# Tile 1's first attention in tile 1's own thread, feed-forward layers in two PSUM banks, instruction order made anew

**Profile.** The page is one execution under the profiler, slowest core; times in us unless marked ns, Lnnn a source line. Parts: engine busy times, 40 slices in busy tenths (PEclk is TensorE's granted clock), DMA queues, the critical chain, the costliest instruction groups (busy, mean ns, idle before and its releaser), DMA issues.

```text
span 164.4 us, 4090 instructions; the slowest of 8 cores (162.1 to 164.4 us)
## 1 busy us (share of the span) xinstructions
PE 138.7 (84%) x1489; PEld 93.0 (57%) x1489; DVE 105.5 (64%) x340; ACT 73.9 (45%) x163; POOL 65.5 (40%) x175
## 2 busy tenths in 40 slices
PE   0149998388999999999999987999976887999993
PEld 0028535154567666687875555866653635666671
DVE  1872997738897679965485767995234595443542
ACT  4314707033559635546845224576641426563020
POOL 7684390104474952323032020689762115311311
PEclk9999999755999999999999999999999999999999
DMA  4989445100000000001900000000000000000000
GB/s 114 107 255 375 158 121 140 64 0 2 4 2 0 4 4 2 0 4 29 191 8 4 0 2 0 4 0 6 2 4 0 0 0 0 4 0 4 0 16 16
DMA packets 3939, 6.76 MB, mean 41 GB/s; under 512 B 1032, under 2 KB 2960, under 8 KB 3728
## 3 DMA queue, kind: packets, MB, share of 16 engines
q1 hardware_dynamic: 3488, 6.04, 13.5%
q10 hardware_dynamic: 432, 0.46, 1.9%
HBM read 5.59 MB, written 0.92 MB: 40 GB/s over the span
## 4 chain that ended last, share of the span: by engine, by line
PE 71%; DVE 13%; DMA 5%; issue 5%; ACT 3%; POOL 1%; SPq 1%; POOLq 0%; DVEq 0%
PE ps L601 9%; PE ps L577 8%; PE ps L549 7%; PE ps L516 7%; PE ps L640 6%; DMA W<-weights_dram 5%; PE ps L569 5%; DVE mx L1051 5%; PE ps L775 3%; PE ps L683 2%; PE ps L691 2%; PE ps L571 2%; PE ps L619 2%; PE ps L487 2%; PE ps L611 1%
## 5 line engine op out<-in xcount | busy, mean ns | idle before, releaser
L893 ACT ACTIVATE probs<-ps 128x512 f32<-128x512 f32 (+1 forms) x64 | 34.2, 570 | 20.6 <-PE ps L577 20.0
L516 PE MATMUL ps<-K,Q 128*128 128x512 bf16 (+2 forms) x80 | 23.2, 341 | 2.4 <-issue 0.9
L321 POOL TENSOR_TENSOR roots<-mv,power 128x1 f32<-128x1 f32 x14 | 8.4, 597 | 41.9 <-DVE mv L994 41.8
L577 PE MATMUL ps<-Q,K 128*128 128x128 bf16 x240 | 23.2, 219 | 0.7 <-DVE Q L1061 0.6
L1049 DVE CUSTOM_DVE_ANT_0 junk<-ps,maskq_add 128x512 bf16<-128x512 f32 x32 | 21.1, 688 | 3.7 <-PE ps L516 3.1
L577 PEld LDWEIGHTS ps<-Q,K 128*128 128x128 bf16 x240 | 18.1, 98 | 7.8 <-ACT probs L893 0.9
L1051 DVE TENSOR_REDUCE mx<-ps 128x1 f32<-128x512 f32 (+2 forms) x32 | 18.4, 615 | 3.3 <-PE ps L516 3.2
L450 POOL TENSOR_TENSOR mx<-mx 128x4 f32<-128x4 f32 x20 | 4.1, 205 | 35.6 <-DVE mx L1051 23.7
L549 PE MATMUL ps<-idle 128*128 128x512 bf16 x64 | 17.6, 380 | 0.6 <-ACT probs L893 0.6
L601 PE MATMUL ps<-probs,V 128*32 128x128 f32 x480 | 16.6, 276 | 0.0
L844 ACT COPY hT<-ps 128x128 f32<-128x128 f32 x14 | 3.7, 267 | 23.5 <-PE ps L469 23.5
(11 more groups left out here) (206 smaller groups left out, 275.5 us busy)
## 6 DMA issues: line engine op xcount, KB each, us to landing
W<-weights_dram SPq DMA_DIRECT2D x2, 512.0 KB, 10.3
W<-weights_dram SPq DMA_DIRECT2D x1, 896.0 KB, 11.1
k_store<-ctx_parts SPq DMA_DIRECT2D x6, 128.0 KB
rows<-rows_dram SPq DMA_DIRECT2D x1, 516.5 KB, 11.7
K<-k_store SPq DMA_DIRECT2D x2, 192.0 KB
K<-k_store SPq DMA_DIRECT2D x3, 128.0 KB, 6.3
K<-k_store SPq DMA_DIRECT2D x1, 384.0 KB, 5.3
cT<-ctxT_dram ACTq DMA_DIRECT2D x1, 256.0 KB, 3.6
```

Of the source, the lines that this page charges most:

```text
L321: G.tensor_tensor(roots[:, t, 0:1], mv[:, t, 2:3], power[:, 0:1], ALU.pow).then_inc(sem(f"root_ready{t}"), 1)
L516: ins = mm(dst[:, i * keys:(i + 1) * keys], Q[p][:, a, tile_of(t)], K[p][:, b, 0:keys], start=p != 2, stop=True, skip_group_check=True)
L577: ins = mm(dst[:, at:at + P], K[p][:, b, tile_of(kt)], Q[p][:, a, tile_of(t)], start=p == 3 and kt == 0, stop=True, skip_group_check=True)
L893: A.activation(probs[:, n % PROBS, 0:width_of(n)], bank(EB[n % 2])[:, 0:width_of(n)], ACT.Exp, scale=SCALE[FOURS[q][0]]).then_inc(sem("pro ...
```

**Timings so far.**

| what | value |
|---|---|
| time, 3 runs | median 167.51 us, 166.61 to 180.92 |
| the profiled execution: its own time | 166.44 us |
| the profiled execution: span of the slowest core | 164.4 us, mean granted TensorE clock 0.967 |
| busy on that core | TensorE 138.7 us (84%), VectorE 105.5 (64%), ScalarE 73.9 (45%), GpSimd 65.5 (40%) |
| chain that ended last, by engine | PE 71%, DVE 13%, DMA 5%, issue 5%, ACT 3% |

**Task.**

```python
x = x + linear_attn(ln(x))        # p=0: causal, 16 heads of 8, phi = elu + 1, num / (den + eps)
x = x + cross_attn(ln(x), ctx)    # p=1: 16 heads of 8, 512 keys, masked softmax
x = x + top2_of_8_experts(ln(x))  # "moe"
x = x + window_attn(ln(x))        # p=2: 16 heads of 8, causal, window of 128
q = ln(x); qe = ln1(q + differential_attn(q, ctx))   # p=3: 8 heads of 16, 512 keys
x = x + ln2(qe + relu(qe @ ffn_w1 + b1) @ ffn_w2 + b2)
h = gelu(rmsnorm(ln(x)) @ ternary(w_up))             # "last": 128 -> 512
x = x + rmsnorm(h) @ ternary(w_down)                 # 512 -> 128
```

**Modification.** On TensorE and VectorE tile 1's part of the linear attention leaves tile 0's thread and becomes `first_stage_of_tile1`, the beginning of thread B; the semaphores of the scores and masked scores are split by tile. The first layer of each feed-forward pair writes half its hidden columns to C[t] and half to OUT[t], and signals each half. ScalarE then keeps two of the four ReLU blocks and VectorE the other two; each half of the GELU waits for its own half of the product; the second layer's result goes to C[t] and the sum of squares to OUT[t]. The order strings of all four engines are new. TensorE's has 69 steps of I where it had 64, and the other counts that differ do so because of the moved steps and a ReLU step that VectorE gains in each thread.

```diff
 ORDER = {
     "tensor":
-        "AAKKAKAKAAAAAAAAAAAAAAABAAABAAABXXAXXXBXBXNXEEXBXEENXXEEXVXBEBNEXXEBXEXEXNEXVEEXXAEEXVXXNVEAXEEANXEAXEEXVXAENA"
...
+        "AAAKKAAKKAABAAAAABABABBBABAABAABXXXAXBXXBNXXEEBBBXEXEXNXVXEXBXEXENXEEXENXEXEVXEXENXEXEVVANXAEEAXEAEXXEEVAXAEXN"
...
     "vector":
-        "PABPPAPBPPPPPKAAAAPKPAPAAAAAAAAPAPPPPPAPAPPPBABXXBXXXXNXXXXNXXBXXNXXXXNXXXXXNXXKAXNXAXAXXANAAAXXAANAAAXXAXNXBX"
...
+        "PPPPPPABPABPPPPPAAAPAPPKPAPKABAABPBABBAPAPPPBABXXBXXXXNBXXXXXNXXXXXNXXXXNXXNXXAXNXAXKAXXAAXNAXAAXANAAAXXAXXNBX"
...
     "scalar":
-        "PPAAKKAAAAKKAKKKKAKBAAABKAAKBBPEEEEEEEBPEEEEBEEEEEAEEAEEEAEEAEEAEEAEAAEEEAAAEABEBEEEEEBEEABABAABBBAABBBEBEEEEE"
...
+        "AAPAPAAAKKAKKAKAKBKAKAKBKABKAPBEEBEEEEEEEEEBEEEEEAEAEEEAEEAEAEEEEAEKAAEEAAEAEABBEEEEBEEEEBPAABAAAABBBBBEBEEEEB"
...
-                        pe.wait_ge(sem("first_probs"), 8)
+                        pe.wait_ge(sem("first_probs1"), 4)
...
             def wide(name, t):
 
                 for n in range(FC):
-                    ins = mm(bank(C[t])[:, n * P:(n + 1) * P], w(name, n * P, P), hT[:, tile_of(t)], start=True, stop=True)
-                ins.then_inc(sem(f"{name}_out{t}"), 1)
+                    ins = mm(bank((C, OUT)[n // 2][t])[:, n * P:(n + 1) * P], w(name, n * P, P), hT[:, tile_of(t)], start=True, stop=True)
+                    if n % 2:
+                        ins.then_inc(sem(f"{name}_out{t}"), 1)
...
                 yield
+                pe.wait_ge(sem(f"ffn_kept{t}"), 2)
                 for n in range(FC):
-                    pe.wait_ge(sem(f"ffn_kept{t}"), n + 1)
-                    ins = mm(bank(OUT[t])[:, 0:D], hidden[:, t, n, :], w("ffn2", n * D, D), start=n == 0, stop=n == FC - 1)
+                    if n >= 2:
+                        pe.wait_ge(sem(f"ffn_kept_dve{t}"), n - 1)
+                    ins = mm(bank(C[t])[:, 0:D], hidden[:, t, n, :], w("ffn2", n * D, D), start=n == 0, stop=n == FC - 1)
                 ins.then_inc(sem(f"ffn_out{t}"), 1)
                 yield
...
 
                 pe.wait_ge(sem(f"gelu_done{t}"), 1)
-                narrow("down", t, "down_out", "gelu_done")
+                for n in range(FC):
+                    if n == 2:
+                        pe.wait_ge(sem(f"gelu_done{t}"), 2)
+                    ins = mm(bank(C[t])[:, 0:D], hidden[:, t, n, :], w("down", n * D, D), start=n == 0, stop=n == FC - 1)
+                ins.then_inc(sem(f"down_out{t}"), 1)
                 yield
                 for n in range(FC):
                     pe.wait_ge(sem(f"squared{t}"), n // 2 + 1)
-                    ins = mm(bank(C[t])[:, 0:1], squares[:, t, n, :], ones[:, 0:1], start=n == 0, stop=n == FC - 1)
+                    ins = mm(bank(OUT[t])[:, 0:1], squares[:, t, n, :], ones[:, 0:1], start=n == 0, stop=n == FC - 1)
                 ins.then_inc(sem(f"squares_out{t}"), 1)
                 yield
...
-                scores(0)
+                first_scores(0)
                 yield
                 pe.wait_ge(sem("kTM_ready"), 1)
                 mm(bank(C[1]), kTM[:], V[0][:, 0].rearrange("p h e -> p (h e)"), start=True, stop=True).then_inc(sem("kv_proj"), 1)
                 c1_free[0] = True
                 yield
-                scores(1)
-                yield
-                for m in range(2, 6):
-                    if m < 4:
-                        scores(m)
-                        yield
-                    for n in (2 * m - 4, 2 * m - 3):
-                        if n == 4:
-                            pe.wait_ge(sem("KV_ready"), 1)
-                        sums(n)
-                        yield
+                first_scores(1)
+                yield
+                for n in range(4):
+                    first_sums(n)
+                    yield
+
...
+            def first_sums(n):
+                t, j = n // 4, J_ORDER[n % 4]
+                pe.wait_ge(sem(f"first_probs{t}"), n % 4 + 1)
+                dst = bank(OUT[t])[:, j % 2 * P:(j % 2 + 1) * P]
+                for i in range(4):
+                    ins = mm(dst[32 * i:32 * i + 32], V[0][:, t, 4 * j + i, :], probs[:, n, i * P:(i + 1) * P],
+                             start=n % 4 == 0, stop=t == 0 and j >= 2, skip_group_check=True)
+                if t:
+                    for i in range(4):
+                        ins = mm(dst[32 * i:32 * i + 32], KV[:, 4 * j + i, :], qf[:, tile_of(1)], start=False, stop=j >= 2, skip_group_check=True)
+                if n % 4 == 3:
+                    ins.then_inc(sem(f"first_out{t}"), 1)
+
+            def first_stage_of_tile1():
+                first_scores(2)
+                yield
+                first_scores(3)
+                yield
+                for n in range(4, 8):
+                    if n == 4:
+                        pe.wait_ge(sem("KV_ready"), 1)
+                    first_sums(n)
+                    yield
 
             def tile(t):
                 if t == 0:
                     yield from first_stage()
+                else:
+                    yield from first_stage_of_tile1()
                 yield from tail(0, t)
                 yield from take(1, t)
                 if t == 0:
...
                 yield
-                for n in range(FC):
+                for n in range(2):
                     act.wait_ge(sem(f"ffn1_out{t}"), 1)
                     A.activation(hidden[:, t, n, :], bank(C[t])[:, n * P:(n + 1) * P], ACT.Relu, bias=c("ffn1", n)).then_inc(sem(f"ffn_kept{t}"), 1)
                 yield
                 turned("last", t)
                 yield
-                act.wait_ge(sem(f"up_out{t}"), 1)
-
                 act.wait_ge(sem(f"ffn_out{t}"), 1)
 
                 act.wait_ge(sem("probs_ready"), len(UNITS))
                 for i in range(2):
-                    A.activation(hidden[:, t, 2 * i:2 * i + 2].rearrange("p n q -> p (n q)"), bank(C[t])[:, i * S:(i + 1) * S], ACT.Gelu).then_inc(sem(f"gelu_done{t}"), 1)
+                    act.wait_ge(sem(f"up_out{t}"), i + 1)
+                    A.activation(hidden[:, t, 2 * i:2 * i + 2].rearrange("p n q -> p (n q)"), bank((C, OUT)[i][t])[:, i * S:(i + 1) * S], ACT.Gelu).then_inc(sem(f"gelu_done{t}"), 1)
                 yield
 
...
                 for n in range(4):
                     masked(n)
                     yield
+
+            def masked(n):
+                t = n // 4
+                dve.wait_ge(sem("prepared"), PREPARED["tri"])
+                dve.wait_ge(sem(f"first_scores{t}"), n % 4 + 1)
+                V_.tensor_tensor(probs[:, n, :].rearrange("p (i q) -> p i q", i=4), bank(SCORES[n % 4]).rearrange("p (i q) -> p i q", i=4),
+                                 tri[:].unsqueeze(1).to_broadcast([P, 4, P]), ALU.mult).then_inc(sem(f"first_probs{t}"), 1)
+
+            def first_stage_of_tile1():
+                dve.wait_ge(sem("dve_prepared"), DVE_PREPARED["own"])
                 dve.wait_ge(sem("kv_proj"), 1)
                 V_.tensor_tensor(KV[:], bank(C[1]).rearrange("p (h e) -> p h e", h=16), own[:].unsqueeze(2).to_broadcast([P, 16, VW]),
                                  ALU.mult).then_inc(sem("KV_ready"), 1)
...
                     yield from first_stage()
+                else:
+                    yield from first_stage_of_tile1()
                 yield from tail(0, t)
                 yield from take(1, t)
                 yield from tail(1, t)
...
                 yield
+                dve.wait_ge(sem(f"ffn1_out{t}"), 2)
+                for n in range(2, FC):
+                    V_.tensor_scalar(hidden[:, t, n, :], bank(OUT[t])[:, n * P:(n + 1) * P], c("ffn1", n), 0.0, ALU.add, ALU.max).then_inc(sem(f"ffn_kept_dve{t}"), 1)
+                yield
                 dve.wait_ge(sem(f"ffn_biased{t}"), 1)
                 dve.wait_ge(sem(f"ffn_out{t}"), 1)
-                link(V_.tensor_tensor(acc[:, t, :], acc[:, t, :], bank(OUT[t])[:, 0:D], ALU.add))
+                link(V_.tensor_tensor(acc[:, t, :], acc[:, t, :], bank(C[t])[:, 0:D], ALU.add))
                 yield from norm_affine("ln2", "ln2_g", t, X, X[:, t, :])
                 yield from norm("last", t, X, hn)
                 for i in range(2):
...
-                V_.tensor_scalar(rms[:, t:t + 1], bank(C[t])[:, 0:1], 1.0 / FF, None, ALU.mult).then_inc(sem(f"square_sums{t}"), 1)
+                V_.tensor_scalar(rms[:, t:t + 1], bank(OUT[t])[:, 0:1], 1.0 / FF, None, ALU.mult).then_inc(sem(f"square_sums{t}"), 1)
...
                 dve.wait_ge(sem(f"down_out{t}"), 1)
-                V_.scalar_tensor_tensor(X[:, t, :], bank(OUT[t])[:, 0:D], rms[:, t:t + 1], X[:, t, :], ALU.mult, ALU.add).then_inc(sem(f"x_last{t}"), 1)
+                V_.scalar_tensor_tensor(X[:, t, :], bank(C[t])[:, 0:D], rms[:, t:t + 1], X[:, t, :], ALU.mult, ALU.add).then_inc(sem(f"x_last{t}"), 1)
```

(42 more changed lines are left out.)

**Outcome.** Faster: a run takes 1.3% less time than it did.

The kernel after takes 164.88 us (median of 4 runs, 164.64 to 165.53), the kernel before 167.71 us in the same comparison. The ratio is 0.9873, with a 95% interval of 0.9833 to 0.9913: 1.3% or 2.1 us faster, clear of noise, within 2%. One run of the kernel before, 180.92 us, was in the slower state that some executions of any kernel show; it counts in the median and not in the ratio. The forecast was 163.5 us with a range of 160.5 to 167.0.

The account below looks back on a forecast made before the run. Latency bounds the kernel to about 45 us, a busy TensorE to about 120 us, then a chain through all engines. 2.5 + 0.7 + 0.8 = 4.0 us takes 167.5 to about 163.5 us, range 160.5 to 167.0.

Parts of the forecast that it names:

- Tile 0's tail 2.5 us sooner: At the start: with tile 1's work behind in its own thread, tile 0's tail begins about 2.5 us sooner.
- 0.7 us from a held clock: In the hole before tile 0's norm: a denser TensorE may keep the clock, counted 0.7 us of up to 3.
- 0.8 us from two banks: Last tile's feed-forward layers: ReLUs shared by two engines save about 0.5 us, an earlier first GELU half about 0.3.
- "I count nothing" for the new order of the middle: In the saturated middle: the new order may shift waits either way, and nothing was counted for it.
- The rival: Tile 1 reaches cross attention later; start gain lost before window attention: 167 us, or 169 with another low-clock hole; no separate chance.

**Why the prediction was right in its direction and forecast twice the gain.**

The forecast was 163.5 us, 4.0 us less than before; measured were 164.88 us and a ratio of 0.9873, 2.1 us less. The time lies in the range, and part of that is luck: two gains at the start that the forecast did not have, 0.6 us and 1.5 us on the mean of the cores, stand against losses in the middle and at the end that it did not have either.

**Main cause.** Tile 1's scores, masks and sums no longer stand on TensorE and VectorE between tile 0's linear attention and its tail, and fill the hole in which TensorE waits for tile 0's norm instead. With this move alone the kernel before fell from 167.45 to 164.66 us. With tile 1's work put back ahead of tile 0's tail the changed kernel took 169.8 us, 4.9 us more; part of these is the lower clock, which every core then had for 10.2 to 13.7 us. So the move alone gives as much as the whole change kept; what the two banks and the earlier projection added, the new order took back.

**Tile 0's tail 2.5 us sooner.** Right, and nearly exact. With the move alone tile 0's attention result was turned (transposed by TensorE, the first step of the tail) at 23.9 us instead of 26.3 on the mean of eight cores, and VectorE's last row came 2.5 us sooner.

**0.7 us from a held clock.** The forecast was that a denser TensorE in that hole keeps the clock. The clock does follow the hole. Before, every core ran at a granted clock of 0.50, the lower level of 1.2 GHz, for 6.8 to 10.2 us from about 30 us on, where on core 2 TensorE had been busy 1.04 of the 4 us from 28 to 32 us; after, five of eight cores never fell. With tile 1's work put back and the hole empty it was 10.2 to 13.7 us on every core. By the Trainium skill, page "TensorE: Matmul & The Clock Gate", section "Part 1: The HAM clock gate", the array's clock is halved while it idles and released again by activity; the rows agree in the main. Three cores of the changed kernel still fell, core 1 with TensorE busy 3.07 of the same 4 us. The price of the lower clock was not isolated. In the changed kernel the stretch from the first maxima to the turn of the first cross attention took 22.9 us on a core that kept the clock and 24.3 on one that lost it for 6.8 us, 1.4 us. With the move alone seven cores were at half clock for 3.4 us only, and the stretch from the first maxima to the last attention's turn took 105.8 us for 106.7 in the same order, 0.9 us less. So 0.7 us is of the right size.

**0.8 us from two banks.** The right way and somewhat large. In the changed kernel the first layer pair of the last tile, from its first product to its use on VectorE, took 2.70 us for 2.99, and the second, from its first product to the last row, 4.51 for 4.88: 0.66 us together. With the banks alone on the kernel before the same two stretches took 2.80 and 4.73 us, 0.34 us less together; the ratio was 0.9942 (0.9908 to 0.9977), which is 0.4 to 1.5 us.

**A step that was missed: the projection.** The forecast read the moved work out of the diff and passed over the first letters of TensorE's order, which put the first projection ahead of the context products. That order alone, on the kernel before, gave nothing (167.37 against 167.07 us), though the projection started 4.0 us sooner: the same products still stood ahead of tile 0's turn, in a TensorE that was nearly always busy. Added to the move it gave another 1.2 us (163.47 against 164.66), mostly on the slowest core, whose first context product had waited 3.46 us for its weights. What else of the new order acts at the start was not tried: the changed kernel has its first maxima at 31.8 us, the kernel with both the move and the projection first at 33.4. On two cores of the changed kernel the start came so soon that the first maxima then waited 1.4 and 2.2 us for the keys from DRAM, a new limit. Its chain of waits, core 3:

```profile
16.67 7.59 DMA k_store<-ctx_parts
24.29 0.65 SPq L287
26.30 5.77 DMA K<-k_store
```

**The step that failed: "I count nothing" for the new order of the middle, and no term at all for it at the end.** It cost 3.0 us between the first maxima and the last row, and 0.4 behind it. From the first maxima to the last row the changed kernel took 127.6 us on the mean of the cores. The kernel before with the move and the projection first, but the old order from the first maxima on and without the two banks, took 124.6 and ran in 163.47 us.

- 2.6 us of the difference lie between the first maxima and the last attention's turn (108.4 for 105.8 us). There the idle gaps of over 0.25 us before TensorE's products sum to 9.2 to 11.4 us on the eight cores of the changed kernel and to 7.3 to 8.2 us in the other, at nearly the same count of products (1188 to 1201, and 1190 to 1205). It is not the earlier start that is spent: with the context products put ahead again the changed kernel had its first maxima at 36.2 us, later than the kernel before, and no lower clock behind them, and it still took 127.1 us from there to the last row for 125.4. Which letters of the order do it was not tried and stays open.
- 0.4 us lie in the last layers (19.2 for 18.8 us), although the two banks save 0.66 us there. They are VectorE held up by GpSimd: the new order puts weight roundings of 1.3 to 2.0 us beside the last tile's tail, where a scaling of 128x8 took 1.30 us instead of 0.23. With them moved to where GpSimd idled the last layers took 18.1 us, 1.1 less, and the changed kernel 163.88 us for 164.88.
- 0.4 us lie behind the last row. TensorE's new order ends with a row of its products of zeros, which last until 1.9 us after VectorE's last instruction, and the spans end 2.3 to 2.6 us after it, for 2.0 to 2.1 in every kernel with the old order. No run left these products out, so this is read from the traces and not tried.

**The rival** was a gain at the start spent before the window attention, for 167 us or more. Only part of it happened: of 3.7 us gained up to the first maxima 2.2 were left at the first turn behind both cross attentions. 1.1 us went between the turns of tile 0's and tile 1's cross attention results (24.2 us for 23.1); another 1.1 went later, between the last two turns ahead of the final one.

**What to carry to other kernels.**

Where each engine follows a fixed order, moving work off the path is worth what stands between a finished result and its next step; starting something sooner is worth nothing while the same work is still ahead of that step. Judge a change that comes with a new order as two changes: put the old order back where the code allows, since here that was worth 3.0 us from the first maxima on, more than the second bank. And after a gain at the start look for what the slack used to hide: a load that lands late on one core of eight, an idle hole that lowers the clock, an engine that now runs beside a critical one, filler products that outlast the last store.

**What the runs showed of the hardware.**

- VectorE's instruction lasted until GpSimd's had ended. A tensor_scalar on 128x8 that took 0.23 us alone took 1.30 us when it started 0.01 us ahead of a GpSimd tensor_tensor of 1.26 us and ended 0.03 us behind it; a scalar_tensor_tensor of 0.35 us took 1.31 and ended 0.15 us after GpSimd's. All eight cores of the changed kernel show both, at 1.29 to 1.32 us. The Trainium skill, page "SBUF — State Buffer", section "SBUF: two separate sides", calls the port pair that the two engines share an exclusive lock, which one of them holds for a whole instruction; the rows agree. Not every overlap costs: with the roundings moved, the same tensor_scalar of tile 0 began 0.08 us ahead of a GpSimd tensor_scalar of 2.0 us and took 0.23 us.
- TensorE's first long products ran at half pace although the window's granted clock reads 1.00: two 128x512 products took 2.04 us at 10.78 us and 1.04 us at 16.89 us, in the kernel before, both on core 2. A clock column of 1.00 at the start of a kernel is no proof of full speed.
- In the changed kernel with the context products put ahead of the projection, core 5, TensorE was busy 2.55 us of the 5 from 14 to 19 us, with idle gaps of 1.69 and 0.76 us; the granted clock was then 0.50 from 19 to 24 us, under 5 us of full work. Core 2 of the same run was busy 2.56 us of these 5 and kept a granted clock of 1.00: the same work can fall or not, from core to core.
